# Ten waits and instructions of TensorE moved from ahead of its weight-dependent branch to behind it

**Profiler page.** One profiled execution on the slowest core, in us unless ns is written; L12 is line 12 of the kernel. 1 busy time (PEld: TensorE's weight loads), 2 busy tenths in 40 slices (PEclk: granted clock), 3 DMA queues, 4 the chain that ended last, 5 costly groups with the idle time before them and its releaser, 6 DMA issues. The chain is left out here.

```text
span 653.6 us, 9756 instructions
## 1 busy us (share of the span) xinstructions
PE 585.9 (90%) x2241; PEld 361.9 (55%) x2241; DVE 556.2 (85%) x1538; ACT 535.6 (82%) x849; POOL 418.9 (64%) x571
## 2 busy tenths in 40 slices
PE   1366699999999999999999999999999999999994
PEld 0122256575656666565756565665756566656662
DVE  2978899989899999999999999999899899875543
ACT  4776587979798998979797988979797988967773
POOL 4553447677767768767677677686757675553442
PEclk9778799999999999999999999999999999999998
DMA  8010000000010101010000101010000101000001
GB/s 292 2 33 17 19 17 17 16 19 16 18 33 18 33 18 33 18 34 1 21 29 18 32 19 32 18 33 18 18 17 1 34 2 33 2 16 2 16 2 32
DMA packets 26574, 17.02 MB, mean 26 GB/s; under 512 B 1168, under 2 KB 25744, under 8 KB 26256
## 3 DMA queue, kind: packets, MB, share of 16 engines
q1 hardware_dynamic: 26512, 16.34, 8.1%
HBM read 12.14 MB, written 4.19 MB: 25 GB/s over the span
## 5 line engine op out<-in xcount | busy, mean ns | idle before, releaser
L906 ACT ACTIVATE hid<-p_f,scale 128x512 f32<-128x512 f32 x128 | 87.9, 687 | 65.0 <-PE p_f L2255 64.6
L2255 PE MATMUL p_f<-a_lo,w_hi 128*128 128x512 f32 x320 | 134.2, 419 | 1.6 <-DVE a_lo L289 0.7
L2255 PE MATMUL p_f<-a_hi,w_hi 128*128 128x512 f32 x320 | 125.9, 394 | 0.0
L2255 PE MATMUL p_f<-b_lo,w_hi 128*128 128x512 f32 x256 | 111.4, 435 | 2.3 <-DVE b_lo L289 0.9
L2255 PE MATMUL p_f<-b_hi,w_hi 128*128 128x512 f32 x256 | 100.6, 393 | 0.0
L900 ACT ACTIVATE a_hi<-hid 128x512 fp32r<-128x512 f32 x128 | 79.1, 627 | 2.9 <-DVE hid L1640 1.6
L432 POOL TENSOR_TENSOR nd<-factors,pq 128x512 f32<-128x512 f32 x32 | 38.7, 1210 | 63.3 <-DVE pq L1507 63.3
L289 DVE TENSOR_TENSOR a_lo<-hid,a_hi 128x512 fp32r<-128x512 f32 x96 | 65.6, 703 | 9.5 <-ACT a_hi L900 8.9
L2255 PEld LDWEIGHTS p_f<-a_lo,w_hi 128*128 128x128 f32 x320 | 60.3, 188 | 21.1 <-issue 7.0
L416 POOL TENSOR_TENSOR rstd<-var,minus_half 128x4 f32<-128x4 f32 x64 | 70.0, 1098 | 2.2
L289 POOL TENSOR_TENSOR b_lo<-hid,b_hi 128x512 fp32r<-128x512 f32 x32 | 45.4, 1430 | 38.7 <-DVE fired_all L1548 26.3
(11 more groups left out here) (143 smaller groups left out, 1437.5 us busy)
## 6 DMA issues: line engine op xcount, KB each, us to landing
xa<-in_x SPq DMA_DIRECT2D x16, 256.0 KB, 2.8
xb<-in_x SPq DMA_DIRECT2D x16, 256.0 KB, 3.1
out<-y_out SPq DMA_DIRECT2D x15, 256.0 KB, 3.5
kk<-in_ffn SPq DMA_DIRECT2D x1, 1024.0 KB, 7.0
hid<-in_ffn SPq DMA_DIRECT2D x1, 1024.0 KB, 9.6
mix<-in_mix SPq DMA_DIRECT2D x1, 512.0 KB, 6.2
gate<-in_ffn SPq DMA_DIRECT2D x1, 512.0 KB, 5.6
mix<-in_mix SPq DMA_DIRECT2D x1, 320.0 KB, 3.8
```

The lines of the kernel that those rows point to most:

```text
L906: act.activation(hid[:, m], p_f[m % 2][:, :], ACT.Gelu, scale=scale[:, 1 + layer, m:m + 1]).then_inc(s_gelu[layer], 1)
L2255: last = pe.matmul(out_, w[:, b], x[:, k], start=(k == 0 and t == 0), stop=(k == n - 1 and t == len(terms) - 1))
```

**Timings so far.**

| | before |
|---|---|
| median of 3 runs | 655.56 us (653.09 to 656.09) |
| profiled execution: its time | 655.56 us |
| profiled execution: its span | 653.6 us |
| TensorE busy | 585.9 us (90%) |
| VectorE busy | 556.2 us (85%) |
| ScalarE busy | 535.6 us (82%) |
| GpSimd busy | 418.9 us (64%) |

**Task.**

```python
def time_mix(x, tmk, tmv, tmr, w_decay, u_first, Wk, Wv, Wr, Wo):
    xx = time_shift(x)
    xk = x * tmk + xx * (1.0 - tmk)
    ...
    k = xk @ Wk
    v = xv @ Wv
    sr = jax.nn.sigmoid(xr @ Wr)
    return sr * wkv(w_decay, u_first, k, v) @ Wo
...
x = x + lif(time_mix(layer_norm(x, ln1_s, ln1_b), ...))
x = x + lif(channel_mix(layer_norm(x, ln2_s, ln2_b), f_tmk, f_tmr, fWk, fWr, fWv))
...
h = jax.nn.silu(_tlin(x, w1_w, w1_s)) * _tlin(x, w2_w, w2_s)
h = jax.nn.gelu(_tlin(h, h1_w, h1_s), approximate=False)
h = jax.nn.gelu(_tlin(h, h2_w, h2_s), approximate=False)
return _tlin(h, w3_w, w3_s)
```

**Patch.** In the TensorE program, the end of the opening moves to the start of the part behind the branch. The order of the instructions that compute does not change, nor does any wait; what changes is where in this order the wait for the flag, the register load and the branch stand. The branch now comes after the spikes of group 0's channel mix have been turned, and ahead of turning the spikes of group 1's time mix and of the k product of group 2. The moved instructions are laid down twice now, once in each form.

```diff
@@ -2337,14 +2337,14 @@
                     fired_sum(0, G[1])
                     after(pe, s_x2, G[0].n)
                     spikes_turned(1, G[0])
+
+                def onset():
+
                     after(pe, s_x3, G[0].n)
                     spikes_turned(0, G[1])
                     after(pe, s_fired[0], G[1].n)
                     after(pe, s_h_in[0], G[1].n)
                     k_product(G[2])
-
-                def onset():
-
                     after(pe, s_bv[0], G[1].n)
                     v_product(G[2])
                     after(pe, s_z1, G[2].n)
```

**Predicted.** Around the branch the pipeline is still filling and VectorE works almost without a gap, so its delay shifts all that follows. The time before, 655.56 us, plus a likely loss of 1.3 gave 656.9 us, within 654.3 to 659.6.

**Outcome.** Slower: a run takes 0.53% more time than it did.

The changed kernel takes 657.61 us (median of 17 runs, 655.93 to 660.12), the kernel before 654.54 us (median of 17, 652.58 to 657.09). The ratio is 1.0053 with a 95% interval from 1.0037 to 1.0069: slower by 0.5%, or 2.4 to 4.5 us of 654.5. The lowest times (655.93 and 652.58) are 3.4 us apart, the highest 3.0. The two profiled executions took 655.56 us before (span 653.6) and 658.89 us after (span 656.9), 3.3 us apart.

A forecast was written before the change was run, and what follows sets the result against it.

The forecast's parts named there:

- Neither place of the branch waits for the flag that it reads: At the branch, old and new place: the flag is copied at 61.35 us, so no wait for it is counted.
- Before the change the branch was hidden in TensorE's wait for the v product's operand: Between k product (65.97 us) and v product (70.50 us): TensorE idles 2.51 us for VectorE's operand, which hides the branch.
- The size of the branch: Register load and code fetch at the jump: at least about 1.3 and at most about 3.4 us; likely loss 1.3 us.
- the upper bound: Branch in its old place: at most about 3.4 us, from 67.0 us to the arrival of the v product's operand.
- the block of code seen at 67.7 us: Fetch some 0.7 us after the k product's second half can have been issued, taken for the jump's target.
- the lower bound: Branch in its old place: costs at least about 1.3 us, given beside the code fetch at about 67.7 us.
- the 0.15 us that VectorE's sum had to spare: VectorE's sum of 66.33 us waits for the transposes behind the moved branch with some 0.15 us to spare.
- VectorE's list passes the delay on, and nothing gives it back: Behind the branch: VectorE works almost without a gap, so 0.4 to 2.5 us are lost, likely 1.3, and never regained.
- The strongest way to a faster kernel: At the new branch: fetch made ahead, 0.79 us idle covers the branch, later code fetched earlier; 655.0 us, no separate chance given.

The follow-up runs named there:

- the one with a near target: Changed kernel with the long form replaced by one wait for the flag, so the taken branch's target lies a few instructions ahead; 653.27 us, ratio 0.9995 (0.9977 to 1.0012).

**Why the prediction was right in direction and too small in size.**

The prediction was 656.9 us, within 654.3 to 659.6; the kernel takes 657.61. It held in direction and in the mechanism of the loss, and missed in the size of one term. The forecast loss was 1.3 us and at most 2.5; the medians are 3.1 us apart. That 656.9 comes so near to 657.61 is in part luck: it was added to 655.56, the median of the first three runs, and the median of 17 is 1.0 us lower. It gave a chance of 0.74 to a change within 0.5% and 0.18 to a slower one beyond that, and the measured ratio of 1.0053 lies just beyond.

**The main cause.** TensorE's branch jumps over the whole long form to code that has to be brought first: a block of about 16 KB moves while the branch lasts, and the branch takes 3.3 to 3.5 us of its sequencer here, the register load ahead of it 0.49. Ahead of the change this time passed while TensorE waited for the v product's operand anyway. After it, it falls where the next transposes could start at once, and VectorE, whose list has no slack there, waits 3.09 us. With the changed kernel's forms exchanged, so that the branch goes straight on to the form that runs, its record falls from 3.50 us to 0.09 and the kernel takes 653.05 us, the time of the kernel before (ratio 1.0001, 0.9985 to 1.0018).

**Neither place of the branch waits for the flag that it reads.** Right. After the change the flag is copied at 62.04 us, in 0.14, and the register load starts at 64.8. With load, branch and long form removed and all waits left in the new place, the ratio is 1.0010 (0.9990 to 1.0029).

**Before the change the branch was hidden in TensorE's wait for the v product's operand.** Right, but only just. It ended at 66.7 + 3.34 = 70.04 us, some 0.3 us ahead of the operand. With the short form laid down first in the kernel before, the branch in its old place takes 0.09 us and the time stays (ratio 1.0003, 0.9982 to 1.0025).

**The size of the branch: at least 1.3 and at most 3.4 us, from which a likely loss of 1.3 us was taken.** This is the step that failed. Load and branch take 0.49 + 3.34 = 3.8 us before and 0.49 + 3.50 = 4.0 after, above the upper bound. Two inferences were wrong. The upper bound counted from 67.0 us, when half of the k product's time was over; the sequencer runs ahead of the products and had begun the load at 66.1. And the block of code seen at 67.7 us was taken for nearly the end of the branch, when 2.3 us still passed between that block and the branch's end (67.7 to 70.04; after, 2.5, 66.3 to 68.8); what passes in this time, no run shows. From 67.0 to the block it is 0.7 us, and no row was given for the other 0.6 of the lower bound. The trace of the kernel before holds both durations and starts, in the sequencer's records of the two instructions, and the sum did not use them. With 3.8 us from 64.8 it would have given 68.6 instead of 65.57, and, less the 0.15 us that VectorE's sum had to spare, a loss of about 2.9 us.

The Trainium skill ("Runtime: NRT & Kernel Launch", Instruction fetch mechanics) says that a taken branch whose target lies outside the two blocks of code at hand can go on only when the block of the target has been fetched by DMA. The runs agree: taken and far 3.30 to 3.76 us, taken and near 0.215 us, not taken 0.09 us, and a block of about 16 KB moves inside the far ones alone. In the runs without a far jump, the one with a near target and the one with no branch, the queue of these blocks carried 19 packets and in the others 21. "Advanced Engine Details and Errata" of the Trainium skill (Control Flow Timing) puts a compare-and-branch at about 108 ns, which is between the two near ones measured here. For the far one the measurement decides: by an estimate from that figure the change would have been free, since 0.49 + 0.11 us fit into the 0.79 us that TensorE idled ahead of the transposes.

**VectorE's list passes the delay on, and nothing gives it back.** Right. The transposes start 3.41 us later and VectorE's sum 3.27, so the 0.15 us to spare that the prediction gave the sum was right too; the v product starts 3.28 us later, the next group's maximum over time 3.29, and the end comes 3.3 later. The reason given for it, that TensorE is busy throughout from then on, is not what the rows show: TensorE is busy for 6 tenths of the slice with the branch (65.4 to 81.7 us) before the change, and idles 2.51 us ahead of the v product, 2.41 after the change. The delay is carried by VectorE's list. Which of the moved steps waits hardly matters. With the k product alone behind the branch VectorE waits 3.67 us at its maximum over time instead, and the kernel is at 1.0074 (1.0045 to 1.0102) of the kernel before.

**The strongest way to a faster kernel** was that the code had been fetched ahead and TensorE's 0.79 us of idle time ahead of the transposes covered the branch. It didn't happen: the block moves 0.9 us after the branch has started, in both kernels.

**What to carry to other kernels.**

Look up the branch as an instruction of its own, start and duration, ahead of moving anything across it: a jump over a large body is a stall, here of 3.3 to 3.8 us, that the busy shares and the idle times don't show while it is covered. Put it where its engine waits for another anyway, and count the step that follows it, in the list of the engine that works without gaps. Or lay the form that usually runs directly behind the branch, and leave the far jump to where the engine has nothing left to do. In the old place, where the branch was covered, that order gained nothing (ratio 1.0003).

**What the runs showed of the hardware that was not expected.**

A far jump took 3.34, 3.50, 3.30, 3.76 and 3.54 us in five records (the fourth and fifth at the end of the program, over the long form laid down last), so its cost varies by a few tenths; why, no run here tells.

The scatter of the times, 652.6 to 657.1 us for the kernel before, is wider than the loss of 3.1, and part of it comes from ahead of the branch. The columns of these rows from 42 to 54 us are named in the first; PEclk is the clock granted to TensorE, as a share of 2.4 GHz. The profiled execution of the kernel after, all engines:

```profile
core 0: us, PE busy (x) PEld busy (x) DVE busy (x) ACT busy (x) POOL busy (x), PEclk, DMA share, GB/s
42.00:46.00 4.00, 2.80 (x6) 1.25 (x6) 3.49 (x11) 2.25 (x6) 2.40 (x5) 0.50 0.00 0
46.00:50.00 4.00, 3.38 (x4) 1.48 (x5) 2.23 (x4) 2.09 (x4) 0.00 (x0) 0.50 0.00 0
50.00:54.00 4.00, 3.13 (x7) 0.84 (x5) 2.67 (x5) 3.99 (x7) 0.00 (x0) 0.96 0.01 2
```

The changed kernel with the short form first, TensorE alone:

```profile
core 0: us, PE busy (x), PEclk, DMA share, GB/s
42.00:46.00 4.00, 1.49 (x6) 1.00 0.00 0
46.00:50.00 4.00, 3.82 (x8) 1.00 0.00 0
50.00:54.00 4.00, 1.26 (x4) 1.00 0.01 2
```

The code and the order up to this point are the same in both, and the granted clock is not: 0.50, the level of 1.2 GHz, from 42 to 50 us in the one, 1.00, 2.4 GHz, in the other. The second reaches the transposes ahead of the branch at 61.35 us and the first at 64.29. The kernel before was at 0.66 from 46 to 50 us and reached them at 64.20. So spans of single executions must be compared from a common step on. From those transposes to the end it is 592.6 us after the change (656.9 - 64.29) and 593.3 with the k product alone behind the branch (654.6 - 61.33). In the five kernels whose branch is covered, near or absent it is 589.4 before the change (653.6 - 64.20), 589.6 with the short form first in the changed kernel (650.9 - 61.35), 590.7 without a branch (652.0 - 61.28), 590.8 with the short form first in the kernel before (652.6 - 61.78) and 590.8 with the near jump (652.5 - 61.72). So the two groups stand apart, by 1.8 to 3.9 us, and single spans within the second differ by 1.4 even from a common step on.

For the two of 590.8 the rows give a likely reason, again the granted clock: it is 0.50 from 72 to 76 us in both, against 1.00 with the short form first in the changed kernel, and VectorE waits 1.79 and 1.73 us, until 77.3, for a product of TensorE, against 0.17 at the same step in the others. Without a branch the clock is not it: there one subtraction of VectorE, at 135.89 us, took 1.96 us, against 0.70 in the changed kernel with the short form first; why, no run here tells.
